# Score bias moved forward in each sorting step, and the first chunk's score inputs prepared one stage earlier

**Profile.** One profiled execution on the slowest core, in us unless ns is written; L12 is line 12 of the kernel. 1 busy time (PEld: TensorE's weight loads), 2 busy tenths in 40 slices (PEclk: granted clock), 3 DMA queues, 4 the chain that ended last, 5 costly groups with the idle time before them and its releaser, 6 DMA issues. The chain is left out here.

```text
span 2090.7 us, 35235 instructions
## 1 busy us (share of the span) xinstructions
PE 1944.8 (93%) x11938; PEld 1199.9 (57%) x11938; DVE 1603.9 (77%) x3816; ACT 1042.1 (50%) x2239; POOL 426.6 (20%) x862
## 2 busy tenths in 40 slices
PE   6869999999999999999989999998888999999998
PEld 3433333333333333333269999997766777777776
DVE  6778998888888888888356555554888999999983
ACT  3426667777677777777855555554521112222112
POOL 4654123322222222222212212221000000000000
PEclk9978999999999999999999999999989999999998
DMA  5555301111111111110112232214610000000005
GB/s 198 180 174 165 126 28 50 50 40 63 65 63 46 65 64 65 65 64 12 52 62 84 84 113 81 86 52 152 197 41 21 12 10 21 21 21 21 11 11 166
DMA packets 112984, 151.57 MB, mean 72 GB/s; under 512 B 13092, under 2 KB 95662, under 8 KB 112432
## 3 DMA queue, kind: packets, MB, share of 16 engines
q1 hardware_dynamic: 96384, 107.73, 16.0%
q0 software_dynamic: 13344, 40.16, 5.6%
q10 hardware_dynamic: 3088, 1.58, 0.4%
HBM read 85.82 MB, written 65.31 MB: 72 GB/s over the span
## 5 line engine op out<-in xcount | busy, mean ns | idle before, releaser
L882 ACT ACTIVATE at_wt<-at_B 128x512 f32<-128x512 f32 (+3 forms) x1280 | 607.3, 538 | 250.6 <-PE at_B L981 234.1
L1285 DVE TENSOR_REDUCE at_piece_max<-at_A 128x1 f32<-128x512 f32 x768 | 488.7, 682 | 65.5 <-PE at_A L962 62.8
L999 PE MATMUL at_O<-at_wt,at_v 128*32 128x512 f32 (+3 forms) x2560 | 313.2, 542 | 0.0
L1282 DVE CUSTOM_DVE_ANT_0 at_junk<-at_A,s_hide 128x128 bf16<-128x128 f32 (+3 forms) x512 | 230.1, 487 | 68.8 <-PE at_A L962 68.4
L774 POOL TENSOR_SCALAR_AFFINE_SELECT at_wt<-at_wt 128x128 f32<-128x128 f32 x512 | 147.8, 294 | 606.3 <-ACT at_wt L882 597.3
L1506 PE MATMUL ex_H<-ex_xT,ex_w_in 128*128 128x256 f32 x1920 | 248.5, 286 | 4.4 <-DVE ex_xT L1615 4.4
L1506 PEld LDWEIGHTS ex_H<-ex_xT,ex_w_in 128*128 128x128 f32 x1920 | 237.6, 193 | 4.7 <-DVE ex_w_out L1640 4.7
L2259 ACT ACTIVATE l_act_g<-l_G 128x512 f32<-128x512 f32 x80 | 47.9, 599 | 306.1 <-PE l_G L2173 241.8
L962 PE MATMUL at_A<-s_k,s_q 96*128 96x512 bf16 (+2 forms) x480 | 165.7, 363 | 22.0 <-PEq L105 9.7
L1654 DVE TENSOR_TENSOR ex_h<-ex_act_a,ex_H 128x256 f32<-128x256 f32 x160 | 66.8, 417 | 145.8 <-ACT ex_act_a L1561 145.1
L981 PE MATMUL at_B<-s_q,s_k 99*128 99x512 bf16 x480 | 160.3, 352 | 5.9 <-ACT at_wt L882 4.9
(11 more groups left out here) (290 smaller groups left out, 2925.4 us busy)
## 6 DMA issues: line engine op xcount, KB each, us to landing
buf<-at_room POOLq DMA_DIRECT2D x10, 1040.0 KB, 11.0
s_first_rows<-buf SPq DMA_DIRECT2D x40, 260.0 KB, 2.7
expert_out<-at_room POOLq DMA_DIRECT2D x8, 1024.0 KB, 5.0
s_raw_in<-in_W_in SPq DMA_DIRECT2D x8, 1024.0 KB
mx_ye<-expert_out SPq DMA_DIRECT2D x32, 256.0 KB, 3.7
q_parts<-parts SPq DMA_DIRECT2D x16, 384.0 KB, 3.5
s_down<-in_x SPq DMA_DIRECT2D x8, 512.0 KB, 4.6
xn<-s_raw_in SPq DMA_DIRECT2D x8, 512.0 KB, 5.6
```

The lines of the kernel that those rows point to most:

```text
L882: act.activation(wt[(HP * p + h) % NE_][:, q0:CH], pB_of(p, h, u)[:, q0:CH], ACT.Exp, scale=D ** -0.5).then_inc(wt_ready, 1)
L999: pe.matmul(pO[j % 2][rows, q0:CH], vs[n % 3][:, kt // TPC, kt % TPC, :], wt[(HP * p + h) % NE_][:, q0:CH], start=kt < 2 and not late, sto ...
L1282: ins = dve.tensor_tensor_reduce(junk[(HP * i + h) % 4][:, 0:w], pA[slot % NA][:, 0:w], hide[:, CH - w:CH], 1.0, NEG, ALU.add, ALU.max, ac ...
L1285: ins = dve.tensor_reduce(top, pA[slot % NA][:, 0:w], AX.X, ALU.max)
```

**Old kernel.**

| What | Value |
|---|---|
| time, median of 3 runs | 2086.99 us |
| the profiled execution's own time | 2092.38 us |
| its span | 2090.7 us |
| granted TensorE clock, mean over the span | 0.975 |
| TensorE busy (matmul) | 1944.8 us, 93% |
| VectorE busy | 1603.9 us, 77% |
| ScalarE busy | 1042.1 us, 50% |
| GpSimd busy | 426.6 us, 20% |
| the stretch 1500 to 1520 us (end of mixing): TensorE, VectorE, ScalarE busy | 12.50, 14.38, 8.57 us |
| the stretch 1520 to 1540 us (start of layer1): TensorE, VectorE, ScalarE busy | 14.21, 13.17, 6.15 us |
| the stretch 1700 to 1800 us (inside layer1): TensorE, VectorE, ScalarE busy | 94.44, 91.20, 19.62 us |

**Task.**

```python
# attention of layer 1: 16 heads of 16, 32 patterns
scores = einsum('blhe,bshe->bhls', query @ Wq + bq, keys)
A = sparsemax(scores / sqrt(16))      # sort, running sum, support, tau, max(z - tau, 0)
out = einsum('bhls,bshd->blhd', A, values)   # then a transpose and @ Wo + bo
# experts of layer 1
scores = sigmoid(xf @ gate_w.T + lb_bias)
topw, topi = top_k(scores, 2); topw = topw / (topw.sum(-1) + 1e-8)
for e in range(8):
    sel, cnt = (topi == e).any(-1), (topi == e).sum()
    wmean = (topw * (topi == e)).sum() / max(cnt, 1)
    out += where(sel, mlp_e(xf) * wmean, 0)   # mlp: silu(x @ gw.T) * (x @ uw.T) @ dw.T
out += shared_mlp(x)
```

**Modification.** In each step with a score tile, the bias is now added after the step's first sorting item (before: after the last, or ahead of the first threshold item). For the first chunk, the high parts of its score inputs are copied by ScalarE at steps 12 and 13 of mixing's 16, and the low parts are made by VectorE in the two steps behind the last; `xT_score` is a tile kept over both blocks. The first chunk's four score tiles go to four banks (`pZ`, the two of `pD`, `pU[1]`) and wait for nothing; the turned picks and their mask come behind them. The matmul with ones over `expert_sums`, the means, and their scaling of `down` move from step 0 to step 1 of the first chunk, and `expert_sums`, `count` and `inv_count` get tiles of their own.

```diff
+def score_rows(s, c, k):   # moved out of layer1, as score_view(s, a, k)
@@ mixing, scalar @@
                     normal(t - 1)
+                if t in SCORES_AT:          # (STEPS - 4, STEPS - 3)
+                    act.wait_ge(xnT_ready, STEPS // B)
+                    k = SCORES_AT.index(t)
+                    act.copy(score_view(s, 0, k), score_rows(s, 0, k))
@@ mixing, vector @@
+                if STEPS <= t < STEPS + EC:
+                    dve.wait_ge(xnT_ready, SCORES_AT[t - STEPS] + 1)
+                    dve.tensor_tensor(score_view(s, 1, t - STEPS), score_rows(s, 0, t - STEPS),
+                                      score_view(s, 0, t - STEPS).bitcast(F32), ALU.subtract)
@@ layer1 @@
-        expert_sums = early(2, NX)
-        count, inv_count = (early(NX) for _ in range(2))
+        expert_sums = sb("expert_sums", [P, 2, NX])
+        count, inv_count = (sb(name, [P, NX]) for name in ("count", "inv_count"))
+        FIRST_Z = [pZ[:]] + [b[:].rearrange("p w e -> p (w e)") for b in pD] + [pU[1][:]]
+        def z_bank(c, t):
+            return pZ[:] if c else FIRST_Z[t]
@@ layer1, tensor @@
             def scores(c, t):
-                if t == 0:
-                    pe.wait_ge(score_low, EC * (c + 1))
+                if c and t == 0:
+                    pe.wait_ge(score_low, EC * c)
                     wait(pe, wT_ready, TPC * (c - 1))
-                wait(pe, z_ready, TPC * c + t)
+                if c:
+                    pe.wait_ge(z_ready, TPC * c + t)
...
-            scores(0, 0)
+            for t in range(TPC):
+                scores(0, t)
             pe.wait_ge(chosen_step, PICKED)
...
-            for t in range(1, TPC):
-                scores(0, t)
...
+                    if c == 0 and i == 1:
+                        pe.wait_ge(z_ready, TPC)
                     up(c, i)
-                    if c == 0 and i == 0:
+                    if c == 0 and i == 1:
                         pe.wait_ge(ones_ready, 1)
@@ layer1, scalar @@
-            for k in range(EC):
-                columns(0, k)
             high(0)
...
-                    if c == 0 and i == 0:
+                    if c == 0 and i == 1:
                         act.wait_ge(share_step, MEAN)
@@ layer1, vector @@
-            for k in range(EC):
-                score_lows(0, k)
             pick()
             keep_scores(0, 0)
-            mask()
             low(0)
             for t in range(1, TPC):
                 keep_scores(0, t)
+            mask()
             shares()
...
-                    if c == 0 and i == 0:
+                    if c == 0 and i == 1:
                         means()
                     scored_next = c + 1 < NCH and SCORE <= i < SCORE + TPC
                     for n, item in enumerate(items_of(i)):
-                        if item == SORTS and scored_next:
-                            keep_scores(c + 1, i - SCORE)
-                            scored_next = False
                         if item < SORTS:
                             sort(c, item)
                         else:
                             threshold(c, item - SORTS)
+                        if scored_next and n == 0:
+                            keep_scores(c + 1, i - SCORE)
...
-                    if scored_next:
-                        keep_scores(c + 1, i - SCORE)
```

More of the change, by code:

```diff
@@ L85, in token_columns, with score_view @@
     return normal_rows(s).rearrange("p (t k) n -> p t k n", k=EC)
+def score_rows(s, c, k):
+    cols = token_columns(s)[:, c // NQ * 8:(c // NQ + 1) * 8, k].rearrange("p t (r j) -> p j t r", j=QT)
+    return cols[:, c % NQ * TPC:(c % NQ + 1) * TPC]
+def score_view(s, a, k):
+    return s[f"xT_score{a}"][:, k].rearrange("p j (t r) -> p j t r", r=16)
 class Steps:
@@ L1747, in mixing @@
         SPLIT_AT = 4
+        SCORES_AT = (STEPS - 4, STEPS - 3)
         x_rows = d["x"].rearrange("b (t w p) e -> (b t) p w e", p=P, w=2)
@@ L1991, in layer1 @@
         xT = token_columns(s)
-        xT_score = [sb(f"xT_score{a}", [P, EC, TPC, P], F32R) for a in range(2)]
+        xT_score = [s[f"xT_score{a}"] for a in range(2)]
         xp = [sb(f"xp{u}", [P, 2, EC, CH], F32R) for u in range(2)]
@@ L2090, in wait @@
                 eng.wait_ge(sm, v)
[L2092 to L2099, removed]
         block = ctx.enter_context(nc.Block())
@@ L2124, in scores @@
             def scores(c, t):
-                if t == 0:
-                    pe.wait_ge(score_low, EC * (c + 1))
+                if c and t == 0:
+                    pe.wait_ge(score_low, EC * c)
                     wait(pe, wT_ready, TPC * (c - 1))
-                wait(pe, z_ready, TPC * c + t)
+                if c:
+                    pe.wait_ge(z_ready, TPC * c + t)
                 steps = [(a, b, k) for a, b in TERMS for k in range(EC)]
                 for a, b, k in steps:
-                    ins = pe.matmul(pZ[:], xT_score[a][:, k, t, :], s[f"to_scores{b}"][:, k, :],
+                    ins = pe.matmul(z_bank(c, t), xT_score[a][:, k, t, :], s[f"to_scores{b}"][:, k, :],
                                     start=(a, b, k) == steps[0], stop=(a, b, k) == steps[-1])
@@ L2216, in _ @@
                         pe.wait_ge(share_step, SUMMED)
-                        pe.matmul(pO[:, 0:2 * NX], ones[:], expert_sums.rearrange("p a e -> p (a e)"),
+                        pe.matmul(pO[:, 0:2 * NX], ones[:], expert_sums[:].rearrange("p a e -> p (a e)"),
                                   start=True, stop=True).then_inc(picked_turned, 1)
@@ L2241, in mixed @@
                     act.wait_ge(x_low, NQ)
-                    act.wait_ge(score_low, EC * NQ)
+                    act.wait_ge(score_low, EC * (NQ - 1))
                 act.copy(s["mixed"][n // (TILES // B)][:, n % (TILES // B), :], pO[:]).then_inc(ao_ready, 1)
@@ L2247, in columns @@
                 wait(act, z_made, TPC * c)
-                act.copy(score_view(0, k), score_rows(c, k)).then_inc(score_cols, 1)
+                act.copy(score_view(s, 0, k), score_rows(s, c, k)).then_inc(score_cols, 1)
             def high(c):
@@ L2292, in keep_scores @@
                     wait(dve, wT_made, TPC * (c - 1))
-                dve.tensor_tensor(z[c % 2][:, t, :], pZ[:], s["score_bias"][:], ALU.add).then_inc(z_ready, 1)
+                dve.tensor_tensor(z[c % 2][:, t, :], z_bank(c, t), s["score_bias"][:], ALU.add).then_inc(z_ready, 1)
             def sort(c, step):
@@ L2359, in score_lows @@
             def score_lows(c, k):
-                dve.wait_ge(score_cols, EC * c + k + 1)
-                dve.tensor_tensor(score_view(1, k), score_rows(c, k), score_view(0, k).bitcast(F32),
+                dve.wait_ge(score_cols, EC * (c - 1) + k + 1)
+                dve.tensor_tensor(score_view(s, 1, k), score_rows(s, c, k), score_view(s, 0, k).bitcast(F32),
                                   ALU.subtract).then_inc(score_low, 1)
@@ L2415, in means @@
                 dve.wait_ge(picked_turned, 2)
-                dve.tensor_scalar(count, pO[:, 0:NX], 1.0, None, ALU.max).then_inc(share_step, 1)
+                dve.tensor_scalar(count[:], pO[:, 0:NX], 1.0, None, ALU.max).then_inc(share_step, 1)
                 dve.wait_ge(share_step, 11)
-                dve.reciprocal(inv_count, count).then_inc(share_step, 1)
+                dve.reciprocal(inv_count[:], count[:]).then_inc(share_step, 1)
                 dve.wait_ge(share_step, 12)
-                dve.tensor_tensor(mean[:], pO[:, NX:2 * NX], inv_count, ALU.mult).then_inc(share_step, 1)
+                dve.tensor_tensor(mean[:], pO[:, NX:2 * NX], inv_count[:], ALU.mult).then_inc(share_step, 1)
                 dve.wait_ge(share_step, MEAN)
@@ L2644, in build @@
             keep(f"to_scores{a}", [P, EC, H * NPAT], F32R)
+            keep(f"xT_score{a}", [P, EC, TPC, P], F32R)
         keep("top", [P, TILES, 8])
```

**Outcome.** Run time went down by 1.7%.

| | before | after |
|---|---|---|
| median of 6 runs | 2089.59 us (2086.12 to 2092.73) | 2054.68 us (2052.51 to 2055.43) |
| ratio after / before | | 0.9831, 95% interval 0.9818 to 0.9844 |
| span of the profiled execution | 2090.7 us | 2053.5 us |
| mean granted TensorE clock | 0.975 | 0.979 |
| TensorE (matmul), VectorE busy | 1944.8, 1603.9 us | 1933.2, 1604.7 us |

The kernel is 34.9 us faster. VectorE's busy time did not move (1603.9 to 1604.7 us), so what went is waiting and slow running, not work.

The account below looks back on a forecast made before the run. The prediction took the last layer's chunks as bound by TensorE and VectorE together, each waiting at the scores. Its terms, 21 + 4 - 0.5 = 24.5 us off 2087, gave 2062.5; it predicted 2062 us, 8 times in 10 between 2054 and 2073.

Parts of the forecast that it names:

- the loop: Last layer's chunks: nearly all of TensorE's 23.1 us idle for bias additions goes; counted as 20 to 22 us, 21 in the sum.
- the layer's start: Start of the last layer: columns made earlier and four banks bring the second step's sorting 4 us earlier.
- a loss of 0.5 us in mixing: Mixing: making the score columns there, where ScalarE has idle time, was allowed 0.5 us of delay.
- Main cause: Seven chunks making scores: TensorE idles 23.1 us, 14 times, for a late bias addition; moved second, it comes 3.5 or 4.6 us earlier.
- some of the 5 us: First chunk: part of its 5 us wait stays, since VectorE is the later engine there.
- That VectorE can follow: Last layer's chunks: VectorE idled 21.3 and 9.4 us for TensorE, 30.7 us in all, more than the gain.
- The strongest way to the other side: Mid-step addition makes VectorE wait about 1.3 us for unfinished products in all 28 places; ends near 2095 us; slower: 0.02.

**Why the forecast direction was right and its size too small.**

The forecast was 2062 us (2054 to 2073); measured were 2054.68 us, inside the range by only 0.7 us. The forecast gain was 24.5 us, the measured one 34.9. The forecast counted from 2087 us, while the kernel before had a median of 2089.6 us over six runs; from 2087 us the same gain would have given 2052.1 us, below the range, so that the time fell inside it is partly luck. By its terms: the loop was put at 21 us and gave 28.8, the layer's start at 4 and gave 6.6, and a loss of 0.5 us in mixing was not found.

**Main cause, right.** TensorE waited twice in each chunk for a bias addition that stood at the end of a VectorE step, because all score tiles share one PSUM bank. Moving the addition behind the step's first item, and nothing else, brought 25.1 us (2066.66 beside 2091.78 us), and the steady period of a chunk fell from 62.2 to 58.9 us. Undoing only that part of the changed kernel brought 62.2 us back. What counts are the additions of tiles 0 and 2 of each four, which now start 3.5 and 4.6 us earlier in their steps; the other two stand one item later and where they stood. No vector work was removed: VectorE is busy 1604 us in both.

**Step that was undersized: what a wait costs.** The prediction took 23.1 us from the idle time ahead of the matmul rows as the most that could go, and counted 20 to 22. The loop gave 28.8 us (22.2 in seven intervals, 6.6 in the first chunk). The profile's list of waits of the kernel before (1560 to 2040 us) has the same 14 waits ahead of the weight loads too, and there they sum to 29.2 us, 21.9 of them behind the first chunk:

```profile
PEld l_Z L2131 <- DVE l_z L2293: 29.2, 14, 5.9
```

- In the steady chunks the two waits read 1.4 us each by the matmul rows and 1.8 us by the weight loads, but the period fell by 3.4 us, 1.7 for each. A stalled matmul's row starts together with its weight load (both at 1644.85 us), one that did not stall 0.2 us after it, so the idle time ahead of the matmul seems to leave out part of the load that the wait exposed. The Trainium skill says in Perfetto Trace Analysis, section "Tensor Engine Instruction (MATMUL, LD_WEIGHTS)", that the end of a matmul in the profile is an estimate; an idle time is counted from such an end, and these rows, which disagree by 0.4 us on the same wait, agree with that.
- In the first chunk the prediction let some of the 5 us stay, since VectorE is the later engine there. Some did stay, a wait of 2.4 us; but the stretch lost 6.6 us, more than the 5.0 us by which its waits fell (from 5.9 and 1.4 to 2.4 us, by the weight loads). The rest fits the clock, which the prediction did not price. The wait of 5.9 us had dropped the granted clock from 1.00 to 0.50, and the tile and the down product behind it took 2.93 and 3.17 us instead of 1.6 and 1.9. With the addition moved alone, that wait was 2.4 us and the stretch 53.3 us instead of 59.0. The Trainium skill describes two levels of this clock, 1.2 GHz when idle and 2.4 GHz when busy, in TensorE: Matmul & The Clock Gate, section "What's actually happening"; the clock and the durations here agree.

**That VectorE can follow: right.** The prediction took VectorE's 30.7 us of waiting as room for the gain. After the change TensorE has no wait of its own in the middle chunks, where it is busy all the time, and VectorE waits 1.0 us in each, so TensorE now sets the period. The 30.7 us of VectorE's idle time were not free room in the kernel before, though: both engines stood in one closed chain. With only the first of the four additions early, so that one of the two waits was taken away, the other grew from 1.8 to 2.3 us, and the period fell to 61.0 us in four of six intervals, not to the 60.5 that independent waits would give.

**The start: right direction, undersized.** Forecast were 4 us, measured 6.6. The forecast let the four score tiles take about 9 us at a partly lowered clock and the experts start 9.6 us into the layer; they started at 7.3 us, because only the first tile ran wholly at half clock (2.90 us; the next two took 3.22 together). With the four tiles in one bank again, and the score inputs still made early, all four ran at half clock, 2.90 to 2.93 us each, and the second step's sorting came 6.8 us later. With four banks, but the first chunk's score inputs made in the layer's start again, it came 3.2 us later. The two parts sum to 10 us and together bring 6.6, so they are not additive: early inputs with one bank brought nothing (26.9 us to the second step's sorting beside 26.7 in the kernel before), four banks with late inputs 3.4 us (23.3 us). Each is from one execution, and the same start varies by up to 0.8 us between executions (25.9 us with the addition moved alone, beside 26.7), as the clock comes back sooner or later. The start's whole worth was measured by itself: 6.5 us (2085.27 beside 2091.78 us, ratio 0.9968 [0.9958, 0.9979]).

**The 0.5 us for making score inputs in mixing: not found.** Mixing took 84.4, 85.2 and 84.9 us in three kernels that don't make them there and 84.2 to 85.3 us in five that do; the 0.9 us between the traces of before and after are of that spread.

**The strongest way to the other side did not come.** It was that VectorE would wait in mid-step for an unfinished product in all 28 places. In the steady chunks after, its wait for a score product is in no row.

**What stays open.** Of 34.9 us, the loop's 28.8 and the start's 6.6 account for 35.4; the parts measured alone, 25.1 and 6.5, for 31.6. The interval of the first (0.9856 to 0.9903, some 5 us on either side) covers the difference.

**What to carry to other kernels.**

- Where a product's buffer is freed by an engine that also has long work of its own, put the freeing operation as early in that engine's step as its input allows, and compare its end with the moment when the next product is due. Before that moment the exact place did not matter: one item later cost nothing in the steady chunks.
- Price a wait by what a period lasts with and without it, or by the start of the same later row, not by the idle time of one row kind. Where two waits lie in one cycle, don't count them one by one: removing one lets the other grow.
- After a cold stretch, let TensorE's first products run through without pauses, if need be in banks that are idle then; here four banks instead of one took 6.8 us off the start, in one execution. And look at the clock behind each long wait; the slow products behind it belong to its price.

**What the runs showed of the hardware.**

With the first four score tiles in one bank, four products of six matmuls, 128x512 each, with 1.50 us between the last weight load of one and the first of the next (0.78 us by the matmul rows), ran from first to last at a granted clock of 0.50 and took 2.90 to 2.93 us each. Without pauses the clock was 1.00 before the fourth tile, and its six matmuls took 1.52 us. The one-bank case is one execution; the fourth tile without pauses took 1.5 us in each of the five kernels with four banks. In the kernel before and in the one with the addition moved alone there were pauses as well, the first of them with the 0.63 us of turning the picks in it, and there the second tile took 2.52 us in one execution and 1.71 in the other, the third 1.66 and 1.67. So pauses after a stretch at half clock can go with a clock that stays there, and when it comes back varies by itself; what decides it is not shown.

In a stretch at full clock, pauses of 1.8 us by the weight loads did not lower it in any of twelve places in the kernel before. Pauses of 2.3 us, with one tile early, did in two of six, with a tile of 2.58 us at 0.65. Single longer pauses in the first chunk went both ways: 2.36, 4.18 and 5.89 us were followed by slow products, 2.35, 2.37 and 3.49 us were not. The length of the pause alone does not tell.

The Trainium skill tells in TensorE: Matmul & The Clock Gate, section "A second HAM failure mode: psum-queue depth-cycling", of small idle times between groups of matmuls that cycle through PSUM and make the clock swing. With one tile early the clock fell behind two of six pauses and came back each time, which agrees; in the one-bank start it was held at 0.50 and did not swing.
